# Edge blocks of 25 chunks instead of 24 in the typed pass and the two graph convolutions

## The diff under test

The typed pass and the convolutions take blocks of KA = 25 chunks, NA = 129 blocks, of which the last has 23 chunks. Their slab pieces are then 125 columns wide, so HD grows from 5880 to 6125. The last pass keeps K = 24 and NB = 135, with its own narrower table. VectorE's four groups of one-hot matrices per block become 6, 6, 6 and 7 chunks; the ninth triple of PSUM banks holds one chunk, and the semaphores for triples are taken modulo 3 instead of modulo 4. In the convolutions a scratch buffer moves out of the large shared tile, and the first loads wait for the zeroing of the buffers' tails.

```diff
-MW = 5 * K + 1
+MW = 4 * K + 1
+KA = 25
+NA = -(-E // (P * KA))
+LA = -(-E // P) - (NA - 1) * KA
+MA = 5 * KA + 1
 W = 5
-D = K * W
+D = KA * W
 HD = NT // 2 * D
 GN = 4
-GC = K // GN
-TR = K // 3
-RS = GC * ((W + 1) * NT + P)
+GC = KA // GN
+GM = KA - (GN - 1) * GC
+TR = -(-KA // 3)
+RS = GM * ((W + 1) * NT + P)
...
-        Aj = [dram(f"Aj{j}", (NB // 2 + 1, P, 2 * HD), BF16) for j in range(2)]
+        Aj = [dram(f"Aj{j}", (NA // 2 + 1, P, 2 * HD), BF16) for j in range(2)]
...
# typed pass
-                    for k in range(KL if at(b, NB - 1) else K):
+                    for k in range(LA if at(b, NA - 1) else KA):
                         e.indirect_dma_start(
                             gv[j][:, k, 0:64], None, table,
                             bass.IndirectOffsetOnAxis(ap=ix[j][:, k:k + 1], axis=0)).then_inc(sm[f"g{j}"], 16)
...
                 def group(j, g, n):
-                    r, k = g % 2, slice(GC * g, GC * (g + 1))
-                    nc.vector.tensor_tensor(one[r], bc_t(iof, GC, W * NT), bc_f(vw[j][:, k], GC, W * NT), ALU.is_equal)
+                    r, k = g % 2, chunks[g]
+                    m = k.stop - k.start
+                    nc.vector.tensor_tensor(one[r][:, 0:m, :], bc_t(iof, m, W * NT), bc_f(vw[j][:, k], m, W * NT), ALU.is_equal)
...
-                        q = 2 + 3 * (t % 2) + k % 3
+                        q = 2 + 3 * ((j + t) % 2) + k % 3
...
                     e.wait_ge(sm[f"o{j}"], 16 * i + 16)
-                    for t in range(TL if at(b, NB - 1) else TR):
-                        e.wait_ge(sm[f"cm{t % 4}"], done[t // 4])
-                        nc.scalar.activation(aw[j][:, t], trip[t % 2], ACT.Copy).then_inc(sm[f"av{t % 4}"], 1)
+                    for t in range(TL if at(b, NA - 1) else TR):
+                        e.wait_ge(sm[f"cm{t % 3}"], done[t // 3])
+                        m = min(3, KA - 3 * t)
+                        nc.scalar.activation(aw[j][:, :, 3 * t:3 * t + m, :], trip[(j + t) % 2][:, :, 0:m, :],
+                                             ACT.Copy).then_inc(sm[f"av{t % 3}"], 1)
...
# convolutions
-                rest = [big[:, b0:b0 + PT * 64].rearrange("p (t f) -> p t f", f=64),
-                        s.enter_context(nc.sbuf_tensor(f"cr{tag}", [P, PT * 64], F32))[:, :].rearrange("p (t f) -> p t f", f=64)]
+                rest = [s.enter_context(nc.sbuf_tensor(f"cr{tag}{j}", [P, PT * 64], F32))[:, :].rearrange("p (t f) -> p t f", f=64)
+                        for j in range(2)]
...
                 def load(e, h, b, j, i):
                     u = 2 * j + h
+                    if type(b) is int:
+                        e.wait_ge(sm["zf"], 3)
                     e.wait_ge(sm["fr"], 2 * b + (h + 1))
                     e.dma_start(buf[u][:, 0:HD], Aj[j][i][:, HD * h:HD * (h + 1)]).then_inc(sm[f"w{u}"], 16)
 
                 def sync(e):
-                    blocks(e, lambda b, j, i: load(e, 0, b, j, i))
+                    blocks(e, lambda b, j, i: load(e, 0, b, j, i), NA)
...
-                    blocks(e, turn, lambda: e.wait_ge(sm["zf"], 4))
-                    place(NB - 1, 0)
+                    blocks(e, turn, NA, lambda: e.wait_ge(sm["zf"], 4))
+                    place(NA - 1, 0)
```

More of the change, by code:

```diff
@@ L29 @@
 NCH = NB * K
[L30 removed]
+MW = 4 * K + 1
+KA = 25
+NA = -(-E // (P * KA))
+LA = -(-E // P) - (NA - 1) * KA
+NPA = NA * KA * P - E
+NCA = NA * KA
+MA = 5 * KA + 1
 W = 5
[L32 removed]
+D = KA * W
 HD = NT // 2 * D
 GN = 4
[L35 to L37 removed]
+GC = KA // GN
+GM = KA - (GN - 1) * GC
+TR = -(-KA // 3)
+RS = GM * ((W + 1) * NT + P)
 PC_N = 7
@@ L64, in build @@
         basei = sb("basei", [P, NB + 1], I32)
-        basef = sb("basef", [P, NB + 1])
+        basea = sb("basea", [P, NA + 1], I32)
+        basef = sb("basef", [P, NA + 1])
         X = sb("X", [P, NT * 64])
@@ L71, in build @@
         halfi = sb("halfi", [1, 2 * NB + 4], I32)
-        slot = sb("slot", [P, NB])
+        slot = sb("slot", [P, NA])
         dinv = sb("dinv", [P, NT])
@@ L83, in build @@
         OH = [big[:, (j + 2) * KB * P:(j + 3) * KB * P] for j in range(2)]
-        mt = [sb(f"mt{j}", [P, MW], I32) for j in range(2)]
-        ix = [sb(f"ix{j}", [P, K], I32) for j in range(2)]
+        mt = [sb(f"mt{j}", [P, MA], I32) for j in range(2)]
+        ix = [sb(f"ix{j}", [P, KA], I32) for j in range(2)]
         rel = [sb(f"rel{j}", [P, K]) for j in range(2)]
@@ L122, in edge_phase, with blocks @@
             phase(GENERAL + names, lambda sm, block, s: body(sm | own, block, s))
-        def blocks(e, turn, between=None):
+        def blocks(e, turn, count, between=None):
             turn(0, 0, 0)
@@ L127, in blocks, with short_blocks @@
                 between()
-            with e.Fori(0, NB // 2, 1) as i:
+            with e.Fori(0, count // 2, 1) as i:
                 turn(2 * i + 1, 1, i)
                 turn(2 * i + 2, 0, i + 1)
-        def short_blocks(e, turn):
+        def short_blocks(e, turn, count):
             turn(0, 0, 0)
-            with e.Fori(0, NB // 2 - 1, 1) as i:
+            with e.Fori(0, count // 2 - 1, 1) as i:
                 turn(2 * i + 1, 1, i)
                 turn(2 * i + 2, 0, i + 1)
-            turn(NB - 2, 1, NB // 2 - 1)
-            turn(NB - 1, 0, NB // 2)
+            turn(count - 2, 1, count // 2 - 1)
+            turn(count - 1, 0, count // 2)
         def at(b, n):
@@ L179, in ytab @@
             cT = wA[0:64, 0:64]
-            sl, sj = wB[0:D, 0:2 * NB].bitcast(I32), wB[0:D, 2 * NB:2 * NB + 1]
-            sa, sb_ = wC[0:D, 0:NB], wC[0:D, NB:2 * NB]
+            sl, sj = wB[0:D, 0:2 * NA].bitcast(I32), wB[0:D, 2 * NA:2 * NA + 1]
+            sa, sb_ = wC[0:D, 0:NA], wC[0:D, NA:2 * NA]
             H = 2048
@@ L206, in _ @@
                 load(1)
-                loads = [(pcol[:, :], iota[0:1, :].rearrange("a b -> b a")), (basei[:, :], base.to_broadcast([P, NB + 1])),
+                loads = [(pcol[:, :], iota[0:1, :].rearrange("a b -> b a")), (basea[:, :], basa.to_broadcast([P, NA + 1])),
+                         (basei[:, :], base.to_broadcast([P, NB + 1])),
                          (sl, d0s), (sj, jrow), (io[:, :], iota), (idt[:, :], ident), (halfi[:, :], half), (X[:, :], x)]
@@ L358, in loc, with copied @@
                 return s.enter_context(nc.sbuf_tensor(name, shape, dt))
-            gv = [big[:, K * 65 * j:K * 65 * (j + 1)].rearrange("p (k f) -> p k f", f=65) for j in range(2)]
-            o0, o1 = K * 130, K * 130 + K * P
+            gv = [big[:, KA * 65 * j:KA * 65 * (j + 1)].rearrange("p (k f) -> p k f", f=65) for j in range(2)]
+            o0, o1 = KA * 130, KA * 130 + KA * P
             oh = big[:, o0:o1].rearrange("p (k n) -> p k n", n=P)
             aj = [Z[:, 0:HD].bitcast(BF16), big[:, o1:o1 + HD].bitcast(BF16)]
-            aw = [a.rearrange("p (c t s d) -> p t c s d", c=NT, t=TR, s=3) for a in aj]
+            aw = [a.rearrange("p (c k d) -> p c k d", c=NT, k=KA) for a in aj]
             ring = [loc(f"ring{j}", [P, RS], BF16) for j in range(2)]
[L365 to L371, removed]
+            one = [ring[j][:, 0:GM * W * NT].rearrange("p (k v) -> p k v", v=W * NT) for j in range(2)]
+            oex = [ring[j][:, GM * W * NT:GM * (W + 1) * NT].rearrange("p (k v) -> p k v", v=NT) for j in range(2)]
+            olo = [ring[j][:, GM * (W + 1) * NT:RS].rearrange("p (k v) -> p k v", v=P) for j in range(2)]
+            rl = [loc(f"rl{j}", [P, KA]) for j in range(2)]
+            cl = [loc(f"cl{j}", [P, 2 * KA], I32) for j in range(2)]
+            vw = [loc(f"vw{j}", [P, 2 * KA]) for j in range(2)]
+            TL = -(-LA // 3)
+            chunks = [slice(GC * g, GC * (g + 1) if g < GN - 1 else KA) for g in range(GN)]
+            def copied(b, t):
+                return 3 * b + t // 3 + 1
             ag = [PS[0][0:65, P * j:P * (j + 1)] for j in range(2)]
-            pw = [PS[0][:, 2 * P + K * j:2 * P + K * (j + 1)] for j in range(2)]
+            pw = [PS[0][:, 2 * P + KA * j:2 * P + KA * (j + 1)] for j in range(2)]
             iof = PS[1][:, 0:W * NT]
@@ L376, in typed_pass @@
                 "p s (d c) -> p c s d", c=NT) for q in range(2)]
-            wgt_ = [mt[j][:, MW - K:MW].bitcast(F32) for j in range(2)]
+            wgt_ = [mt[j][:, MA - KA:MA].bitcast(F32) for j in range(2)]
             def two(v):
-                return v.rearrange("p (s k) -> p s k", k=K)
+                return v.rearrange("p (s k) -> p s k", k=KA)
             def sync(e):
                 def load(b, j):
-                    e.dma_start(mt[j][:, :], meta[b]).then_inc(sm[f"m{j}"], 16)
+                    e.dma_start(mt[j][:, :], metaA[b]).then_inc(sm[f"m{j}"], 16)
                 def store(b, j, i):
-                    if at(b, NB - 1):
-                        e.wait_ge(sm[f"av{(TL - 1) % 4}"], 2 * b + (TL + 3) // 4)
+                    if at(b, NA - 1):
+                        e.wait_ge(sm[f"av{(TL - 1) % 3}"], copied(b, TL - 1))
                     else:
```

(105 more changed lines are left out.)

48 lines of the change are left out of this document (24 added, 24 removed).

## The program it belongs to

```python
# layer 0: relational convolution, 64 edge types, basis-decomposed weights
W = einsum('rb,bio->rio', comp, basis)
s = segment_sum(x[src] * edge_weight, etype * N + dst, 64 * N).reshape(64, N, 64)
h = relu(einsum('rni,rio->no', s, W) + bias)
y = h + relu(x @ res_w.T + res_b);  out0 = batchnorm(y) * gamma + beta
# layer 1: two graph convolutions over the same edges
norm = dinv[src] * dinv[dst]
h1 = relu(segment_sum((x @ W1)[src] * norm, dst) + b1)       # 128 wide
out1 = segment_sum((h1 @ W2)[src] * norm, dst) + b2          # 64 wide
# layer 2: message MLP on [x[src], x[dst], edge_attr], segment_sum, update MLP
# layer 3: out3 = segment_sum(x[dst], dst)                   # degree * x
```

## The kernel as it stood

| | before |
|---|---|
| time, median of 3 runs | 11377.38 us (11376.17 to 11377.88) |
| profiled execution, its own time | 11378.49 us |
| span of the profile | 11376.7 us |
| PE / DVE / POOL / ACT busy, of the span | 61% / 60% / 56% / 24% |
| DMA, mean over the span | 178 GB/s, 2027.39 MB |
| granted TensorE clock, mean | 0.769 |

### One profiled run, no edit

One profiled execution on the slowest core, in us unless ns is written; L12 is line 12 of the kernel. 1 busy time (PEld: TensorE's weight loads), 2 busy tenths in 40 slices (PEclk: granted clock), 3 DMA queues, 4 the chain that ended last, 5 costly groups with the idle time before them and its releaser, 6 DMA issues. The chain is left out here.

```text
span 11376.7 us, 147081 instructions
## 1 busy us (share of the span) xinstructions
PE 6956.8 (61%) x54172; PEld 5420.8 (48%) x54172; DVE 6830.8 (60%) x8396; ACT 2782.8 (24%) x2569; POOL 6382.2 (56%) x6717
## 2 busy tenths in 40 slices
PE   9955555555555555699999999434343434333335
PEld 4433333333333333599989999423232323333334
DVE  5488888888888888522232222555556556565655
ACT  4333333333333333300000000212121212121212
POOL 4377777777777777100000000577777777777775
PEclk9966767677767676899999999766666666666667
DMA  9933434343434343599979999445454545444542
GB/s 384 396 124 124 134 123 134 124 134 124 134 124 134 124 134 124 190 355 356 355 269 357 355 356 335 120 107 114 107 114 107 113 108 114 107 113 108 113 108 72
DMA packets 584835, 2027.39 MB, mean 178 GB/s; under 512 B 194808, under 2 KB 351026, under 8 KB 459666
## 3 DMA queue, kind: packets, MB, share of 16 engines
q1 hardware_dynamic: 307986, 1289.00, 33.6%
q0 software_dynamic: 206272, 317.25, 12.3%
q10 hardware_dynamic: 70496, 420.11, 10.2%
HBM read 1391.34 MB, written 634.49 MB: 178 GB/s over the span
## 5 line engine op out<-in xcount | busy, mean ns | idle before, releaser
L1270 POOL DMA_INDIRECT big<-Pd,mt x3223 | 3040.9, 944 | 1072.2 <-issue 982.0
L414 POOL DMA_INDIRECT big<-Yd,ix x3223 | 3041.2, 944 | 1012.9 <-issue 981.9
L512 PE MATMUL ps<-ring 128*128 128x490 bf16 x3225 | 1410.3, 537 | 1707.2 <-DVE ring L450 1686.3
L1391 PE MATMUL ps<-big 128*128 128x384 bf16 x2151 | 566.0, 425 | 2465.3 <-DVE big L1304 2465.3
L447 DVE TENSOR_TENSOR ring<-ps,vw 128x2940 bf16<-128x2940 f32 x538 | 1729.9, 3215 | 481.1 <-PE ps L514 480.9
L512 PEld LDWEIGHTS ps<-ring 128*128 128x128 bf16 x3225 | 415.9, 129 | 2464.6 <-issue 1607.5
L1391 PEld LDWEIGHTS ps<-big 128*128 128x128 bf16 x2151 | 245.3, 120 | 2687.8 <-DVE big L1304 2496.9
L646 PE MATMUL ps<-big,cb 128*128 128x192 bf16 x13230 | 1115.2, 246 | 0.0
L646 PEld LDWEIGHTS ps<-big,cb 128*128 128x128 bf16 x13230 | 1084.7, 98 | 11.4
L533 ACT ACTIVATE big<-ps 128x1470 bf16<-128x1470 f32 x536 | 766.5, 1467 | 1272.0 <-PE ps L514 1272.0
L533 ACT ACTIVATE Z<-ps 128x1470 bf16<-128x1470 f32 x539 | 771.4, 1467 | 1238.3 <-PE ps L514 1238.3
(11 more groups left out here) (218 smaller groups left out, 11645.4 us busy)
## 6 DMA issues: line engine op xcount, KB each, us to landing
Yd<-big SPq DMA_DIRECT2D x196, 1024.0 KB, 8.8
Aj<-Z SPq DMA_DIRECT2D x68, 2940.0 KB
big<-Aj SPq DMA_DIRECT2D x136, 1470.0 KB, 8.3
cb<-Aj ACTq DMA_DIRECT2D x136, 1470.0 KB, 8.5
Aj<-big SPq DMA_DIRECT2D x67, 2940.0 KB, 9.5
cb<-Aj SPq DMA_DIRECT2D x134, 1470.0 KB, 8.3
Z<-Aj ACTq DMA_DIRECT2D x134, 1470.0 KB, 8.5
dr<-in_dstr SPq DMA_DIRECT2D x135, 1152.0 KB, 7.8
```

The lines of the kernel that those rows point to most:

```text
L414: e.indirect_dma_start(gv[j][:, k, 0:64], None, table, bass.IndirectOffsetOnAxis(ap=ix[j][:, k:k + 1], axis=0)).then_inc(sm[f"g{j}"], 16)
L512: nc.tensor.matmul(PS[q][:, 0:W * NT], olo[r][:, c, :], one[r][:, c, :], start=True, stop=False)
L1270: e.indirect_dma_start(gv[j][:, k, :], None, Pd, bass.IndirectOffsetOnAxis(ap=mt[j][:, k:k + 1], axis=0)).then_inc(sm[f"g{j}"], 16)
L1391: last = nc.tensor.matmul(ag, oh[j][:, k, :], parts[q][:, 3 * P * c:3 * P * (c + 1)], start=(k == 0), stop=(k == chunks - 1))
```

## Forecast, written ahead of the run

Gathers were taken to bound the typed pass (0 us) and TensorE the convolutions, with larger loads then holding their blocks: 102 - 13 = 89 us saved, last pass unchanged. Predicted 11290 us, range 11270 to 11355.

## On the chip

Run time went down by 0.81%.

The changed kernel takes 11284.56 us (median of 8 runs, 11280.17 to 11286.58) against 11376.79 us of the kernel before in the same series (8 runs). The ratio is 0.9919, 95% interval 0.9908 to 0.993: 92 us less. The profiled executions took 11282.67 us (span 11280.8) and 11378.49 us (span 11376.7); the spans are 95.9 us apart.

What follows compares the result with a forecast made beforehand.

Steps and rivals of the forecast that it cites:

- Typed pass, forecast 0 us: Typed pass: GpSimd's even 1.25 us gather step sets it, gathers stay 3223, so 0 us, plus or minus 5.
- six sets of small operations: Typed pass: VectorE work saved by blocks of 25, absorbed by its waits for gathers, so 0 us.
- Convolutions, 12 blocks of 8.46 us or 102 us off: Both convolutions: TensorE's block costs the same with 120 or 125 columns; six fewer blocks in each save 102 us.
- The larger loads hold the block at 8.51 us and give back 13 us: Convolutions: slabs 25/24 larger need 370 GB/s; DMA queues stretch the block to 8.51 us, leaving 89 us gain.
- The way to the other side: Convolutions: odd 2-byte row starts slow weight loads or transfers, block 9.0 us, 38 us more, 11415 us; slower: chance 0.06.

## Looking back

### Why the prediction was right

The main cause of the 92 us: a block of a convolution costs TensorE 8.47 us whether it uses 120 or 125 of its 128 stationary columns, and each of the two convolutions has six blocks fewer. In the kernel before, with nothing changed but 129 instead of 135 blocks in the convolutions, the time fell from 11377.03 to 11276.98 us and the span by 101.4 us; 12 x 8.467 = 101.6 us. In the changed kernel the two convolutions are 47.6 and 46.0 us shorter, and no other stretch moved by more than 1.3 us.

Point by point:

- **Typed pass, forecast 0 us: right.** GpSimd issues a gather every 1.248 us, and the last of 3223 started at 4588.4 us before and at 4588.1 after. VectorE waited longer for gathers, 289.9 us instead of 197.8; from 1600 to 4200 us its busy time fell by 6 us and its waits for TensorE by 48 us, and its waits for gathers took up the 55 us. So the forecast that those waits absorb the saving held, though most of what they absorbed was not the six sets of small operations that it named. With 20 gathers per block instead of 25 a block fell only from 31.2 to 30.72 us, and the gathers then waited for the buffer that TensorE frees. The typed pass is bound by gathers with 0.5 us to spare per block. Before that run 2.3 us had been expected, with VectorE's waits for TensorE held at 3.1 us per block; they grew to 4.8 us (404.7 us in 2600), and why they grew is not shown.
- **Convolutions, 12 blocks of 8.46 us or 102 us off: right.** TensorE issued 2386 to 2390 matmuls in 200 us at full clock, before and after, 83.8 ns each with the placements counted in. The Trainium skill, "TensorE: Matmul & The Clock Gate", section "Back-to-back issue gap", gives N / 2.4 + 2.5 ns for the isolated gap at full clock, an estimate of 82.5 ns for these 192 moving columns. The 98 large matmuls of a block are 83.5 ns apart in the trace (8.18 us), close to it. The same section says that in a stream of weight loads and matmuls both set the spacing, and that the formula is too low for few columns and too high for many, so the agreement is one of this width.
- **The larger loads hold the block at 8.51 us and give back 13 us: wrong, the term was mis-sized.** It was 0 in the steady part. The block takes 8.473 us at 370 GB/s, and with 4% and 8% more bytes per load it took 8.473 and 8.475 us, at 385 and 400 GB/s and a share of 0.99 and 1.00, with 11285.67 and 11286.7 us in all. With 4% fewer bytes it took 8.473 us too and nothing was won (11285.53 us). The loads had room in time: issued some 12.5 us before they are needed, they land in 8.3 to 8.8 us, with 8% more bytes in 8.7 to 9.0. The error was to read the share as a linear measure of room: it went 0.95-0.96, 0.97-0.98, 0.98-0.99 and 0.99-1.00 for 355, 370, 385 and 400 GB/s. The Trainium skill, "DMA: Bandwidth & Descriptors", section "Where 436 GB/s comes from", says that transfers between HBM and SBUF are bound by the HBM side at about 358 GB/s, which it works out as one core's half of 716 GB/s. By that, a block of 3.14 MB would take 8.76 us, an estimate, and 258 blocks would have given back some 75 us. With one core at work the trace does not agree: the changed kernel itself loads at 370 GB/s, and 400 GB/s was measured.
- **The way to the other side, slab rows on odd multiples of 2 bytes that make a block take 9.0 us: did not happen.** Weight loads take 98 ns before and after, and the block grew from 8.467 to 8.473 us.
- **What was given back came from elsewhere, 8 us in the profiles.** The larger part is a wait that the prediction had passed over. The half-slab row is now an odd number of bf16 elements, the zeroed tail of a buffer begins in the 4-byte word where the load ends, and the change makes ScalarE wait for the zeroing before it loads the fourth buffer. (That the shared word needs this wait is an argument; no run shows it.) The load came 1.8 us later in convolution 2, TensorE waited 2.60 us at the second block, and the 49 matmuls behind it took 5.87 instead of 4.22 us at a granted clock of 0.69. With that wait taken away the stretch up to the second placement was 0.8 us shorter in convolution 1 and 4.3 us in convolution 2, some 5 us of the 8. Another 1.7 us is the steady block, 0.0067 us longer in 127 blocks of each convolution; three placement matmuls with 5 more columns each at 2.4 GHz would be 0.006 us, an estimate, and fewer or more bytes did not change it. The rest, about 1 us, is a wait that stays in convolution 1 and the start of both convolutions, where the first 49 matmuls, below full clock, took 5.56 to 6.97 us over all profiles; what decides that is open.

The mechanism of the gain was right, and it is most of the sum. That 11290 us came within 6 us of the measured 11284.56 is partly luck: the 13 us for the loads were 0, and unforeseen costs of 8 us stood in their place.

### What to carry to other kernels

Where a matmul has the same 128 x 128 stationary tile however full it is, count tiles, not work: filling 125 instead of 120 columns is worth the tiles that fall away, and only in stages that TensorE sets. Read room in the loads from the waits of the consumer and from the time between issue, landing and use, not from a DMA share near 1: here the share rose to 1.00 and TensorE did not wait. When a change adds a wait at a buffer's edge, look at what it does to the first load behind it: here 1.8 us of delay cost 4.3 us. And where one engine sets a stage, time that another engine saves, in work or in waits, turns up as a longer wait for the one that sets the stage, and the room behind it can be smaller than the waits say: 0.5 us per block where 2.3 had been worked out.

### What the runs showed of the hardware

- One core loaded HBM to SBUF at 400 GB/s for 200 us and more, in transfers of 1653.8 KB, while TensorE ran without a wait.
- Stationary tiles and half-slab rows in HBM of which every second starts on an odd multiple of 2 bytes cost nothing that shows in the steady part: 98 ns per weight load and 8.3 to 8.8 us from issue to landing, against 98 ns and 8.3 to 8.6 us before.
- A wait of 2.60 us in a stream of matmuls was followed by some 5.5 us at a granted clock of 0.69, a mix of the two levels of 1.2 and 2.4 GHz, so that it cost 1.65 us more than its own length. A wait of 3.10 us in another run was followed by 5.7 us at 0.70; waits of 0.58 and 0.38 us were followed by matmuls at their usual 4.22 us per 49.
- An indirect gather of 128 rows takes GpSimd 1.248 us from start to start, for rows of 256 bytes in the typed pass and of 512 bytes in the last pass alike.
